# AdaLN + mLSTM + mixture-of-experts kernel: fp32 weight remainders and one memset moved from VectorE to GpSimd, one cast from ScalarE to VectorE

## The chip, the cores and the metric

The kernel runs on one core of a Trainium2 chip. The metric is the device time of one launch in microseconds (us), as the median of several runs. Below, DVE is VectorE, ACT is ScalarE, POOL is GpSimd, PE is TensorE and SP is SyncE.

## The reference, cut to what matters

```python
h = layernorm(x) * (1 + ca) + sa                  # x: 8 rows of 512 tokens, 128 wide
x = x + ga * mlstm(h, ...)                        # RMS norm, q/k/v, gates, 64-wide heads, output projection
h = layernorm(x) * (1 + cb) + sb
logits = h @ Wr + br                              # 8 experts, the best 2 of them, softmax over the 2
hid = relu(einsum('th,ehf->etf', h, W1) + b1)     # all 8 experts, 256 hidden each
y = einsum('etf,efh->eth', hid, W2) + b2
x = x + gb * einsum('te,eth->th', gate, y)
```

sa, ca, ga, sb, cb and gb come from silu(c) @ wmod, per batch row. The time scan of the mLSTM is computed as masked score matrices.

## The kernel before, in words

The eight batch rows (512 tokens each) go through a software pipeline. `body(b, ...)` is written once per engine; each call runs the experts of row b, the end of the mLSTM chain, the second norm and the routing of row b+1, and the start of the chain (first norm, q/k/v, gates, scores) of row b+2, and it loads statistics for row b+3. It goes through steps t = 3 to 18, and every engine has its own list of what it does in each step, so the order on each engine is the order of the program text; there is no scheduler. The first call, `body(-2)`, has no experts and only starts row 0; `body(-1)` starts row 1, ends the chain of row 0, and begins row 0's experts in its last steps (t of 16 and more). Then come five turns of a loop and three last turns. In `body(-2)` and `body(-1)` PE fills its time with dummy matmuls (`keep_busy`, L943) while it waits for the chain.

Each expert matmul is made in three fp32r products: high weight by high input, low weight by high input, high weight by low input. So every weight W1, W2 (128 x 2048 fp32 elements each) is split once, ahead of the first expert:
- the high part, `w1_hi` and `w2_hi`, is a cast on ACT (L491, L493), in `body(-2)` at t = 7; each signals s_whi
- the low part, `w1_lo` and `w2_lo`, is raw minus high. DVE's `weights_lo(n, q)` (L623 to L628) does a quarter of one weight per call, 128 x 512 elements. The four quarters of W1 are in `body(-2)` at t = 10, 11, 12, 13 (L788), those of W2 in `body(-1)` at t = 4, 8, 9, 10 (L790). Each signals s_wlo, and PE waits for 8 of them ahead of its first expert matmul (L957)
- the bias b2 is split by DVE's `b2_parts` (L613), in `body(-2)` at t = 10: two memsets, two casts of 8 x 128, one subtraction

Two more tensors are prepared once. `gateT` (128 x 4096) is set to zero by DVE as its first instruction (L558), and later gets the gates of each row. `sel_r` (128 x 1024, fp32r) is the selection matrix by which PE spreads a gate over the partitions (L1004). POOL builds it as `sel` in the space of `ew` (L428 to L434), and ACT casts it to `sel_r` in `body(-2)` at t = 13 (L496). Both signal s_sel. ACT waits for s_sel to be 2 ahead of its first write of `ew` (L525), PE ahead of `body(-1)` (L1032).

The chain of one row, whose steps the prediction names: DVE takes statistics (L548, L554); POOL's `norm` makes var_eps, xn, rstd, xn (L393 to L403); PE transposes; ACT makes hT; PE, ACT and DVE make kk and qq (L884, L482, L673); POOL takes the RMS power (L412); DVE squares, inverts and copies it (L680, L681, L682), then makes zo, zg, zp, vs (L722 to L737); then `b2_parts` and, at t = 11, a_col (L743). PE transposes a_col (L910), DVE scans it to m_row (L747), PE spreads it (L921), DVE masks it to mb (L750), ACT makes the weights ew (L457, L459), DVE multiplies by the scores (L636), PE multiplies by v (L936), and DVE normalises (L795 to L800, L646, L691).

Of the kernel before, what the change touches and what calls it, by code (L numbers as in the profile page):

```python
# [5 lines left out]
def adaln_mlstm_moe_kernel(  # L6
# [42 lines left out]
    ALU = mybir.AluOpType  # L49
# [31 lines left out]
    with ctx:  # L81
# [282 lines left out]
        def _(pool):  # L364
# [40 lines left out]
            def body(b, end, start, ahead, live):  # L405
                m1, m2 = b + 1, b + 2
                for t in range(LAG, N + LAG):
# [12 lines left out]
                    if live(t - 1) and (t - 1) % N in pool_steps(live):  # L420
# [12 lines left out]
            g.affine_select(out=sel, in_=sel, compare_op=ALU.not_equal, fill=1.0, base=-LO,  # L433
                            pattern=[[-1, E], [0, P]], channel_multiplier=1).then_inc(s_sel0, 1)  # L434
            body(-2, False, True, True, lambda n: False)
            body(-1, True, True, True, lambda n: n >= N)
            with pool.Fori(0, B - 3) as b:
                body(b, True, True, True, lambda n: True)
# [2 lines left out]
        @block.scalar  # L441
        def _(act):
            a = nc.scalar
            act.dma_start(small_rows[R_WF:R_NORM, :], wf_w).then_inc(s_small, 16)
            act.dma_start(small_rows[R_NORM:R_END, :], norm_w.rearrange("(a n) -> a n", a=1)).then_inc(s_small, 16)
            act.dma_start(qk_raw[0:DH, :], Wq).then_inc(s_wqko, 16)
            act.dma_start(qk_raw[DH:2 * DH, :], Wk).then_inc(s_wqko, 16)

            act.wait_ge(s_cols, 1)
            a.activation(tanh_c[:, :], cols[:, R_C:R_C + B], ACT.Tanh, scale=0.5).then_inc(s_tanhc, 1)  # L450

            act.wait_ge(s_mods, 1)
            act.wait_ge(s_dve0, 3)

            def weights(p, j):

                last = a.activation(ew[:, START[j]:START[j] + P], mb[:, j, :], ACT.Exp, bias=a_col[:, j:j + 1], scale=-1.0)  # L457
                if j < NT - 1:
                    last = a.activation(ew[:, START[j] + P:START[j] + WIDTH[j]], bB[:, P * (j + 1):T],  # L459
                                        ACT.Exp, bias=a_col[:, j:j + 1], scale=-1.0)  # L460
                last.then_inc(s_E, 1)

            def body(b, end, start, ahead, live, weights_hi=False):
                m1, m2 = b + 1, b + 2
                for t in range(LAG, N + LAG):
                    if live(t):

                        n = t % N
                        act.wait_ge(s_up, b * N + (t + 1))
                        a.activation(hid[n % 4][:, :], up_bank[n % 2][:, :], ACT.Relu,  # L470
                                     bias=cols[:, R_B1 + n:R_B1 + n + 1]).then_inc(s_hid, 1)
                    if t == 10 and end:
                        a.activation(row(h2_hi, m1), bC[:, :], ACT.Identity, bias=mods[:, 3, bass.ds(m1, 1)],
                                     scale=mods[:, 4, bass.ds(m1, 1)]).then_inc(s_h2hi, 1)
                    if t == N - 1 and end:

                        act.wait_ge(s_gT, m1 + 1)
                        a.activation(row(gateT, m1)[0:E, :], gate_bank[0][0:E, :], ACT.Copy).then_inc(s_ghi, 1)
                    if t == 7 and start:

                        act.wait_ge(s_qk, m2 + 1)
                        a.activation(kk[DH:2 * DH, :], bB[DH:2 * DH, :], ACT.Copy)  # L482
                        a.activation(qq[0:DH, :], bB[0:DH, :], ACT.Copy).then_inc(s_qkT, 1)
                    if live(t - 1):

                        k = (t - 1) % 4
                        act.wait_ge(s_hg, b * N + t)
                        a.activation(hg_hi[k][:, :], hg[k][:, :], ACT.Copy).then_inc(s_hghi, 1)  # L488
                    if weights_hi and t == 7:
                        act.wait_ge(s_w1, 16)  # L490
                        a.activation(w1_hi[:, :, :], w1_raw[:, :, :], ACT.Copy).then_inc(s_whi, 1)  # L491
                        act.wait_ge(s_w2, 16)
                        a.activation(w2_hi[:, :, :, :], w2_raw[:, :, :, :], ACT.Copy).then_inc(s_whi, 1)  # L493
                    if weights_hi and t == 13:
                        act.wait_ge(s_sel0, 3)
                        a.activation(sel_r[:, :, :], sel, ACT.Copy).then_inc(s_sel, 1)  # L496
                    if t == 4 and end:
                        act.wait_ge(s_hhT, m1 + 1)
                        a.activation(hhT[:, :], bB[0:DH, :], ACT.Copy).then_inc(s_hhc, 1)
                    if t == 5 and start:  # L500

                        act.wait_ge(s_xT, m2 + 1)
                        a.activation(hT[:, :], bA[:, :], ACT.Identity, bias=mods[:, 0, bass.ds(m2, 1)],
                                     scale=mods[:, 1, bass.ds(m2, 1)]).then_inc(s_hT, 1)
                    if t == 6 and start:
                        a.activation(sq[:, :], bA[:, :], ACT.Square, bias=mods[:, 0, bass.ds(m2, 1)],
                                     scale=mods[:, 1, bass.ds(m2, 1)]).then_inc(s_sq, 1)
                    if t == 8 and start:

                        a.activation(h_ga[:, :], hT[:, :], ACT.Copy, scale=mods[:, 2, bass.ds(m2, 1)]).then_inc(s_hga, 1)  # L510
                    if t == 9 and end:

                        act.wait_ge(s_x2T, m1 + 1)
                        a.activation(h2T[:, :], bC[:, :], ACT.Identity, bias=mods[:, 3, bass.ds(m1, 1)],
                                     scale=mods[:, 4, bass.ds(m1, 1)]).then_inc(s_h2, 1)
                    if t == 10 and start:
                        act.wait_ge(s_zo, m2 + 1)
                        a.activation(th[:, :, :], zo[:, :, :], ACT.Tanh, scale=0.5).then_inc(s_th, 1)
                    if t == 12 and end:

                        act.wait_ge(s_td, m1 + 1)
                        a.activation(top_e2[:, :], top_d[:, :], ACT.Exp).then_inc(s_te, 1)
                    if start and t in (14, 15, 16):
                        if t == 14 and weights_hi:
                            act.wait_ge(s_sel, 2)  # L525
                        if t == 14:
                            act.wait_ge(s_mask, m2 + 1)
                        if t == 16:
                            weights(m2, 3)
                        weights(m2, t - 14)  # L530

                if live(N - 1):
                    act.wait_ge(s_dn, b * N + N)
                    a.activation(y_sb[:, :], y_bank[:, :], ACT.Copy, scale=mods[:, 5, bass.ds(b, 1)]).then_inc(s_ysb, 1)

            body(-2, False, True, True, lambda n: False, weights_hi=True)
            body(-1, True, True, True, lambda n: n >= N)
            with act.Fori(0, B - 3) as b:
                body(b, True, True, True, lambda n: True)
            last_turns(body)  # L540

        @block.vector
        def _(dve):
# [10 lines left out]
                    last = v.bn_aggr(mv[k][:, j, :], stats[k][:, j, :])  # L554
                last.then_inc(s_mv[k], 1)


            v.memset(gateT[:, :].bitcast(fp32), 0.0).then_inc(s_sel, 1)  # L558

            dve.wait_ge(s_colsT, 1)  # L560
            v.tensor_copy(cols[:, :], bank[0][:, 0:R_END]).then_inc(s_cols, 1)
# [49 lines left out]
                                           ALU.mult, ALU.mult).then_inc(s_wga, 1)  # L611

            def b2_parts():  # L613
                v.memset(b2_hi[:, :].bitcast(fp32), 0.0)
                v.memset(b2_lo[:, :].bitcast(fp32), 0.0).then_inc(s_b2z, 1)
                dve.wait_ge(s_b2z, 1)
                dve.wait_ge(s_b2, 32)
                v.tensor_copy(b2_hi[0:E, :], b2_raw[0:E, :])
                v.tensor_copy(b2_hi[LO:LO + E, :], b2_raw[LO:LO + E, :]).then_inc(s_b2h, 1)
                dve.wait_ge(s_b2h, 1)  # L620
                v.tensor_tensor(b2_lo[0:E, :], b2_raw[0:E, :], b2_hi[0:E, :].bitcast(fp32), ALU.subtract).then_inc(s_b2l, 1)

            def weights_lo(n, q):  # L623

                raw, hi, lo = ((w1_raw, w1_hi, w1_lo), (w2_raw, w2_hi, w2_lo))[n]
                dve.wait_ge(s_whi, n + 1)
                v.tensor_tensor(lo[:, 2 * q:2 * q + 2], raw[:, 2 * q:2 * q + 2], hi[:, 2 * q:2 * q + 2].bitcast(fp32),
                                ALU.subtract).then_inc(s_wlo, 1)  # L628

            def scores_times_weights(m, j):  # L630

# [6 lines left out]
            def body(b, end, start, ahead, live, first=False):  # L638
# [124 lines left out]
                for t in range(LAG, N + LAG):  # L763
# [21 lines left out]
                        row_weights()  # L785
                    if first and t == 10:
                        b2_parts()
                    if first and t in (10, 11, 12, 13):  # L788
                        weights_lo(0, t - 10)
                    if end and not live(0) and t in (4, 8, 9, 10):  # L790
                        weights_lo(1, (4, 8, 9, 10).index(t))
                if start:

                    dve.wait_ge(s_pv, m2 + 1)
# [25 lines left out]
        def _(pe):  # L820
# [124 lines left out]
            def body(b, end, start, ahead, live, first=False, opening=False):  # L945
                for t in range(LAG, N + LAG):
# [4 lines left out]
                    if live(t):  # L951
# [2 lines left out]
                        e, u = divmod(n, NU)  # L954
                        own = b if t < N else b + 1
                        if opening and t == N:
                            pe.wait_ge(s_wlo, 8)  # L957
                            pe.wait_ge(s_h2lo, 1)
                        if t == N and not opening:
                            wait_apart(pe, s_h2lo, own + 1)  # L960
# [102 lines left out]
```

## Time and profile before

| | us |
|---|---|
| three runs | 374.16, 376.42, 377.16 |
| their median | 376.42 |
| the profiled execution, as timed | 374.16 |
| the span in its profile | 372.3 |

The span runs from the first to the last instruction in the trace. The profile's times are counted from the start of the span. The profiled execution is the fastest of the three. Outside the span lie 374.16 - 372.3 = 1.9 us.

### The profile page before, as it was taken

Reading aid. Unit: us, or ns where it says so; the run is one execution under the profiler, and the core shown is the slowest. Engines: PE = TensorE matmul, PEld = TensorE weight load, DVE = VectorE, ACT = ScalarE, POOL = GpSimd, SP = SyncE. Lnnn points to the kernel's source line nnn. Section 1 sums busy time; section 2 is a strip of 40 time slices with the busy share of each in tenths; the row PEclk is TensorE's granted clock in tenths of the full one; section 3 lists DMA queues with packets and bytes.
Section 4 is the critical chain, followed back from the end, with each engine's and each line's share of the span. In section 5 each row is a group of like instructions: output and inputs, shape, how many; then the busy total and the mean of one; then the engine's idle time right before and its main releaser. Section 6 shows DMA issues by size and latency. Waiting matters only on the chain.

```text
span 372.3 us, 6049 instructions
## 1 busy us (share of the span) xinstructions
PE 338.4 (91%) x1744; PEld 271.0 (73%) x1744; DVE 278.2 (75%) x794; ACT 228.4 (61%) x413; POOL 173.9 (47%) x177
## 2 busy tenths in 40 slices
PE   2989789998999899998999899998999899878995
PEld 2868658786878578786878588876877688656883
DVE  7676677897679867886689866896679866675664
ACT  1444326774768575874769385865677485655783
POOL 6911801584437641783447542773307550573240
PEclk9999989998999989998999989998999999998998
DMA  4850000000000000000000000000000000000000
GB/s 123 248 149 0 1 2 1 3 0 2 1 28 0 0 0 28 0 0 0 0 28 0 0 0 28 0 0 0 27 3 0 0 4 28 0 0 2 28 2 28
DMA packets 8965, 7.10 MB, mean 19 GB/s; under 512 B 1195, under 2 KB 7510, under 8 KB 8950
## 3 DMA queue, kind: packets, MB, share of 16 engines
q1 hardware_dynamic: 8722, 6.78, 6.3%
q8 instruction: 8, 0.13, 0.2%
q10 hardware_dynamic: 164, 0.07, 0.1%
q0 software_dynamic: 64, 0.07, 0.1%
q14 instruction: 7, 0.06, 0.1%
HBM read 4.82 MB, written 2.10 MB: 19 GB/s over the span
## 4 chain that ended last, share of the span: by engine, by line
PE 61%; DVE 23%; issue 5%; ACT 4%; POOL 3%; DMA 1%; SPq 1%; DVEq 0%; POOLq 0%; ACTq 0%
PE bank L966 7%; PE bank L968 6%; PE bank L967 6%; PE bank L994 6%; PE bank L984 6%; PE bank L985 5%; PE bank L936 5%; PE bank L1004 4%; DVE hg L769 3%; PE bank L921 2%; PE bank L869 2%; DVE m_row L747 2%; DVE hg_lo L780 2%; DVE top_d L658 2%; DVE zo L722 2%
## 5 line engine op out<-in xcount | busy, mean ns | idle before, releaser
L424 POOL TENSOR_TENSOR hg_lo<-hg,hg_hi 128x512 fp32r<-128x512 f32 x69 | 88.8, 1288 | 90.2 <-ACT hg_hi L488 90.2
L470 ACT ACTIVATE hid<-bank,cols 128x512 f32<-128x512 f32 x128 | 87.3, 682 | 69.8 <-PE bank L968 69.6
L769 DVE TENSOR_TENSOR hg<-hid,bank 128x512 f32<-128x512 f32 x128 | 86.7, 681 | 53.4 <-PE bank L1004 31.8
L488 ACT ACTIVATE hg_hi<-hg 128x512 fp32r<-128x512 f32 x128 | 79.5, 621 | 9.0 <-DVE hg L769 8.8
L966 PE MATMUL bank<-h_hi,w_hi 128*128 (+1 forms) x128 | 58.9, 460 | 0.0
L994 PE MATMUL bank<-hg_lo,w_hi 128*128 128x512 f32 x128 | 52.6, 411 | 1.0 <-DVE hg_lo L780 0.8
L984 PE MATMUL bank<-hg_hi,w_hi 128*128 128x512 f32 x128 | 52.6, 411 | 0.0
L985 PE MATMUL bank<-hg_hi,w_lo 128*128 128x512 f32 x128 | 51.9, 406 | 0.0
L967 PE MATMUL bank<-h_hi,w_lo 128*128 (+1 forms) x128 | 51.6, 403 | 0.0
L968 PE MATMUL bank<-h_lo,w_hi 128*128 (+1 forms) x128 | 51.3, 401 | 0.0
L393 POOL TENSOR_SCALAR var_eps<-mv 128x4 f32<-128x4 f32 x16 | 4.7, 296 | 85.0 <-DVE mv L554 85.0
L780 DVE TENSOR_TENSOR hg_lo<-hg,hg_hi 128x512 fp32r<-128x512 f32 x59 | 44.0, 747 | 0.5
L966 PEld LDWEIGHTS bank<-h_hi,w_hi 128*128 128x128 f32 x128 | 24.8, 194 | 9.5 <-issue 6.0
L994 PEld LDWEIGHTS bank<-hg_lo,w_hi 128*128 128x128 f32 x128 | 24.8, 194 | 9.3 <-DVE hg_lo L780 3.5
L984 PEld LDWEIGHTS bank<-hg_hi,w_hi 128*128 128x128 f32 x128 | 24.7, 193 | 6.1 <-ACT hg_hi L488 0.4
L968 PEld LDWEIGHTS bank<-h_lo,w_hi 128*128 128x128 f32 x128 | 24.7, 193 | 5.9
L985 PEld LDWEIGHTS bank<-hg_hi,w_lo 128*128 128x128 f32 x128 | 24.8, 194 | 5.4
L967 PEld LDWEIGHTS bank<-h_hi,w_lo 128*128 128x128 f32 x128 | 24.9, 195 | 4.1 <-issue 1.4
L1004 PE MATMUL bank<-gateT,sel_r 128*128 (+1 forms) x64 | 26.9, 421 | 0.9 <-DVE gateT L773 0.9
L403 POOL TENSOR_TENSOR xn<-xn,rstd 128x512 f32<-128x512 f32 x16 | 19.4, 1212 | 2.5 <-POOL rstd L400 1.7
L636 DVE TENSOR_TENSOR ew<-ew,bank 128x512 f32<-128x512 f32 (+3 forms) x32 | 15.3, 486 | 5.7 <-ACT ew L459 5.1
L400 POOL TENSOR_TENSOR rstd<-var_eps,minus_half 128x4 f32<-128x4 f32 x16 | 19.5, 1221 | 0.0
(161 smaller groups left out, 594.2 us busy)
## 6 DMA issues: line engine op xcount, KB each, us to landing
out_dram<-x_all SPq DMA_DIRECT2D x8, 256.0 KB, 2.3
w_raw<-in_L_ffn_W_dram SPq DMA_DIRECT2D x1, 1024.0 KB, 8.9
x_all<-in_L_attn_x_dram SPq DMA_DIRECT2D x2, 256.0 KB, 4.1
wmod_sb<-in_L_wmod_dram SPq DMA_DIRECT2D x1, 384.0 KB, 4.7
vo_raw<-in_L_attn_Wv_dram POOLq DMA_DIRECT2D x1, 32.0 KB, 2.3
qk_raw<-in_L_attn_Wq_dram ACTq DMA_DIRECT2D x1, 32.0 KB, 2.8
vo_raw<-in_L_attn_Wo_dram POOLq DMA_DIRECT2D x1, 32.0 KB, 3.5
qk_raw<-in_L_attn_Wk_dram ACTq DMA_DIRECT2D x1, 32.0 KB, 3.1
```

Source lines behind the costliest of these rows:

```text
L424: g.tensor_tensor(hg_lo[k][:, :], hg[k][:, :], hg_hi[k][:, :].bitcast(fp32), ALU.subtract).then_inc(s_lo_pool, 1)
L470: a.activation(hid[n % 4][:, :], up_bank[n % 2][:, :], ACT.Relu, bias=cols[:, R_B1 + n:R_B1 + n + 1]).then_inc(s_hid, 1)
L488: a.activation(hg_hi[k][:, :], hg[k][:, :], ACT.Copy).then_inc(s_hghi, 1)
L769: v.tensor_tensor(hg[k][:, :], hid[k][:, :], gate_bank[n // NU % 2][:, :], ALU.mult).then_inc(s_hg, 1)
L780: v.tensor_tensor(hg_lo[k][:, :], hg[k][:, :], hg_hi[k][:, :].bitcast(fp32), ALU.subtract).then_inc(s_lo_dve, 1)
L966: t_.matmul(dst, w_hi, hx, start=True, stop=False)
L967: t_.matmul(dst, w_lo, hx, start=False, stop=False)
L968: t_.matmul(dst, w_hi, hl, start=False, stop=True).then_inc(s_up, 1)
L984: t_.matmul(y_bank[:, :], w_hi, hg_hi[k][:, :], start=n == 0, stop=False)
L985: t_.matmul(y_bank[:, :], w_lo, hg_hi[k][:, :], start=False, stop=False)
L994: t_.matmul(y_bank[:, :], w_hi, hg_lo[k][:, :], start=False, stop=n == N - 1).then_inc(s_dn, 1)
L1004: t_.matmul(gate_bank[e % 2][:, :], sel_r[:, e, :], row(gateT, own), start=True, stop=True).then_inc(s_gb, 1)
```

## The change

Four things move. (1) DVE's memset of `gateT` becomes POOL's, behind POOL's `body(-2)`. (2) DVE's eight quarter subtractions for `w1_lo` and `w2_lo` become two whole ones of 128 x 2048 on POOL, right behind that memset and ahead of POOL's `body(-1)`. (3) The cast to `sel_r` moves from ACT (t = 13) to DVE, to the front of `b2_parts` (t = 10). (4) The counts follow: PE waits for s_wlo of 2 instead of 8, and ACT's wait for s_sel goes.

```diff
--- before.py
+++ after.py
@@ -433,6 +433,12 @@
             g.affine_select(out=sel, in_=sel, compare_op=ALU.not_equal, fill=1.0, base=-LO,
                             pattern=[[-1, E], [0, P]], channel_multiplier=1).then_inc(s_sel0, 1)
             body(-2, False, True, True, lambda n: False)
+
+            g.memset(gateT[:, :].bitcast(fp32), 0.0).then_inc(s_sel, 1)
+            pool.wait_ge(s_whi, 1)
+            g.tensor_tensor(w1_lo[:, :, :], w1_raw[:, :, :], w1_hi[:, :, :].bitcast(fp32), ALU.subtract).then_inc(s_wlo, 1)
+            pool.wait_ge(s_whi, 2)
+            g.tensor_tensor(w2_lo[:, :, :, :], w2_raw[:, :, :, :], w2_hi[:, :, :, :].bitcast(fp32), ALU.subtract).then_inc(s_wlo, 1)
             body(-1, True, True, True, lambda n: n >= N)
             with pool.Fori(0, B - 3) as b:
                 body(b, True, True, True, lambda n: True)
@@ -491,9 +497,6 @@
                         a.activation(w1_hi[:, :, :], w1_raw[:, :, :], ACT.Copy).then_inc(s_whi, 1)
                         act.wait_ge(s_w2, 16)
                         a.activation(w2_hi[:, :, :, :], w2_raw[:, :, :, :], ACT.Copy).then_inc(s_whi, 1)
-                    if weights_hi and t == 13:
-                        act.wait_ge(s_sel0, 3)
-                        a.activation(sel_r[:, :, :], sel, ACT.Copy).then_inc(s_sel, 1)
                     if t == 4 and end:
                         act.wait_ge(s_hhT, m1 + 1)
                         a.activation(hhT[:, :], bB[0:DH, :], ACT.Copy).then_inc(s_hhc, 1)
@@ -521,8 +524,6 @@
                         act.wait_ge(s_td, m1 + 1)
                         a.activation(top_e2[:, :], top_d[:, :], ACT.Exp).then_inc(s_te, 1)
                     if start and t in (14, 15, 16):
-                        if t == 14 and weights_hi:
-                            act.wait_ge(s_sel, 2)
                         if t == 14:
                             act.wait_ge(s_mask, m2 + 1)
                         if t == 16:
@@ -554,8 +555,6 @@
                     last = v.bn_aggr(mv[k][:, j, :], stats[k][:, j, :])
                 last.then_inc(s_mv[k], 1)
 
-
-            v.memset(gateT[:, :].bitcast(fp32), 0.0).then_inc(s_sel, 1)
 
             dve.wait_ge(s_colsT, 1)
             v.tensor_copy(cols[:, :], bank[0][:, 0:R_END]).then_inc(s_cols, 1)
@@ -611,6 +610,8 @@
                                            ALU.mult, ALU.mult).then_inc(s_wga, 1)
 
             def b2_parts():
+                dve.wait_ge(s_sel0, 3)
+                v.tensor_copy(sel_r[:, :, :], sel).then_inc(s_sel, 1)
                 v.memset(b2_hi[:, :].bitcast(fp32), 0.0)
                 v.memset(b2_lo[:, :].bitcast(fp32), 0.0).then_inc(s_b2z, 1)
                 dve.wait_ge(s_b2z, 1)
@@ -619,13 +620,6 @@
                 v.tensor_copy(b2_hi[LO:LO + E, :], b2_raw[LO:LO + E, :]).then_inc(s_b2h, 1)
                 dve.wait_ge(s_b2h, 1)
                 v.tensor_tensor(b2_lo[0:E, :], b2_raw[0:E, :], b2_hi[0:E, :].bitcast(fp32), ALU.subtract).then_inc(s_b2l, 1)
-
-            def weights_lo(n, q):
-
-                raw, hi, lo = ((w1_raw, w1_hi, w1_lo), (w2_raw, w2_hi, w2_lo))[n]
-                dve.wait_ge(s_whi, n + 1)
-                v.tensor_tensor(lo[:, 2 * q:2 * q + 2], raw[:, 2 * q:2 * q + 2], hi[:, 2 * q:2 * q + 2].bitcast(fp32),
-                                ALU.subtract).then_inc(s_wlo, 1)
 
             def scores_times_weights(m, j):
 
@@ -785,10 +779,6 @@
                         row_weights()
                     if first and t == 10:
                         b2_parts()
-                    if first and t in (10, 11, 12, 13):
-                        weights_lo(0, t - 10)
-                    if end and not live(0) and t in (4, 8, 9, 10):
-                        weights_lo(1, (4, 8, 9, 10).index(t))
                 if start:
 
                     dve.wait_ge(s_pv, m2 + 1)
@@ -954,7 +944,7 @@
                         e, u = divmod(n, NU)
                         own = b if t < N else b + 1
                         if opening and t == N:
-                            pe.wait_ge(s_wlo, 8)
+                            pe.wait_ge(s_wlo, 2)
                             pe.wait_ge(s_h2lo, 1)
                         if t == N and not opening:
                             wait_apart(pe, s_h2lo, own + 1)
```

## Rows read from the trace of the kernel before

**Rows 1.** Page: busy us by engine (share of the span, instructions), then the chain's shares.
```profile
PE 338.4 (91%) x1744; PEld 271.0 (73%) x1744; DVE 278.2 (75%) x794; ACT 228.4 (61%) x413; POOL 173.9 (47%) x177
...
PE 61%; DVE 23%; issue 5%; ACT 4%; POOL 3%; DMA 1%; SPq 1%; DVEq 0%; POOLq 0%; ACTq 0%
```

**Rows 2.** Stages: us, busy PE, PEld, DVE, ACT, POOL, PEclk, DMA share, GB/s.
```profile
23.00:35.00 12.00, 10.39 (x78) 8.81 (x77) 9.25 (x22) 2.36 (x7) 0.00 (x0) 1.00 0.03 7
49.00:51.00 2.00, 1.67 (x7) 1.23 (x7) 1.59 (x15) 0.20 (x1) 0.00 (x0) 0.50 0.00 0
```

**Rows 3.** Chain that ended last, rows of `body(-2)`: start us, us, what.
```profile
18.46 1.20 POOL rms L412
...
23.00 0.60 DVE w_lo L627
23.60 0.08 DVE a_col L743
```

**Rows 4.** DVE in order of time: start us, us, line, what; idle time in brackets.
```profile
1.73 3.47 DVE L558 MEMSET gateT<- 128x4096 f32 x1 [1.73 <-PEq L1052]
...
7.36 1.04 DVE L573 TENSOR_SCALAR wvzo<-cols 128x2 f32<-128x2 f32 x1
...
11.81 0.95 DVE L594 TENSOR_TENSOR mods<-sign_g,mag_g 128x8 f32<-128x8 f32 x1
...
19.84 0.14 DVE L682 COPY vs<-rms 128x4 f32<-128x4 f32 x1
...
21.36 0.17 DVE L733 TENSOR_TENSOR_SCAN zp<-ones,zg 128x3 f32<-128x3 f32 x1
...
21.90 0.17 DVE L614 MEMSET b_hi<- 128x128 f32 x1
...
67.96 1.14 DVE L780 TENSOR_TENSOR hg_lo<-hg,hg_hi 128x512 fp32r<-128x512 f32 x1
```

**Rows 5.** POOL in order of time, same columns.
```profile
7.34 1.04 POOL L397 TENSOR_TENSOR xn<-x_all,mv 128x512 f32<-128x512 f32 x1
...
11.61 1.14 POOL L430 TENSOR_SCALAR_AFFINE_SELECT ew<-ew 128x1024 f32<-128x1024 f32 x1
...
35.71 0.50 POOL L393 TENSOR_SCALAR var_eps<-mv 128x4 f32<-128x4 f32 x1 [16.06 <-DVE mv L554]
...
67.51 1.04 POOL L397 TENSOR_TENSOR xn<-x_all,mv 128x512 f32<-128x512 f32 x1
68.51 1.49 POOL L400 TENSOR_TENSOR rstd<-var_eps,minus_half 128x4 f32<-128x4 f32 x1
```

**Rows 6.** POOL groups by shape: count, busy us, mean ns, idle before.
```profile
L424 POOL TENSOR_TENSOR hg_lo<-hg,hg_hi 128x512 fp32r<-128x512 f32 x69 | 88.8, 1288 | 90.2 <-ACT hg_hi L488 90.2
...
L397 POOL TENSOR_TENSOR xn<-x_all,mv 128x512 f32<-128x512 f32 x16 | 16.7, 1042 | 0.2
...
L428 POOL MEMSET ew<- 128x1024 f32 x1 | 1.0, 952 | 0.0
```

**Rows 7.** DVE group by shape, same columns.
```profile
L677 DVE CAST qz<-qq 64x512 fp32r<-64x512 f32 x8 | 3.7, 464 | 0.2
```

**Rows 8.** DVE, `body(-1)`, in order of time.
```profile
41.84 0.69 DVE L627 TENSOR_TENSOR w_lo<-w_raw,w_hi 128x512 fp32r<-128x512 f32 x1
...
47.37 1.28 DVE L627 TENSOR_TENSOR w_lo<-w_raw,w_hi 128x512 fp32r<-128x512 f32 x2
...
49.14 0.14 DVE L743 TENSOR_TENSOR a_col<-zg,bank 128x4 f32<-128x4 f32 x1
```

**Rows 9.** POOL, `body(-1)`, in order of time.
```profile
41.99 1.44 POOL L403 TENSOR_TENSOR xn<-xn,rstd 128x512 f32<-128x512 f32 x1
```

**Rows 10.** PE in order of time.
```profile
7.87 2.70 PE L833 MATMUL bank<-silu_c,wmod_sb 128*128 128x8 f32 x12 [1.01 <-DMA wmod_sb<-in_L_wmod_dram]
...
23.72 0.60 PE L910 MATMUL bank<-ident,a_col 128*1 128x128 f32 x4 [0.59 <-DVE a_col L743]
...
49.33 1.01 PE L910 MATMUL bank<-ident,a_col 128*1 128x128 f32 x4 [0.68 <-DVE a_col L743]
```

## The prediction

> **What bounds the kernel now.** I read the busy shares first, then the chain that ended last, then the stages. Over the whole span PE is busy 338.4 of 372.3 us and carries 61% of the chain, DVE 23%, POOL 3% [rows 1]. That average hides two regimes. From about 55 us on the expert matmuls keep PE full and nothing in the diff acts there: the moved work is all one-time work. Before 55 us PE is busy too, but partly with its dummy matmuls; what sets the time there is the latency of one row's chain, in which DVE, POOL, ACT and PE take turns. So a microsecond added to that chain before PE's first expert matmul is a microsecond at the end. Two pieces of the moved work stand on this chain: in `body(-2)` the first quarter of w1_lo, 23.00 to 23.60, straight ahead of a_col [rows 3], and in `body(-1)` two quarters of w2_lo, 47.37 for 1.28, ahead of the a_col at 49.14 [rows 8]. POOL looks free for the work: it does nothing from 23 to 35 us [rows 2], its idle time ahead of the norm at 35.71 being 16.06 [rows 5].
>
> **How DVE and POOL disturb each other.** This decides the change, so it is read first. Four places show one engine held until the other's instruction ends:
> - DVE's L573 handles 128x2 elements and takes 1.04, from 7.36 to 8.40 [rows 4]; POOL's xn runs 7.34 to 8.38 [rows 5].
> - DVE's L594 handles 128x8 and takes 0.95, until 12.76 [rows 4]; POOL's affine_select runs 11.61 to 12.75 [rows 5].
> - DVE's hg_lo at 67.96 takes 1.14 [rows 4] while POOL's xn runs 67.51 to 68.55; then POOL's rstd, whose record starts at 68.51, takes 1.49 [rows 5] and has waited for DVE in its turn. So where DVE already waits, it goes ahead of POOL's next instruction.
> - POOL's xn at 41.99 takes 1.44 against 1.04 for L397 [rows 6, 9], beside DVE's w_lo at 41.84 [rows 8].
> The held DVE instructions either read two SBUF tensors (L594, L780) or copy or scale within SBUF (L573). Instructions with one operand from PSUM show nothing of the kind. In the new order the DVE instructions of the held kinds behind POOL's new work are the copy L682, the scan zp L733, the cast to sel_r, the two casts of b2_hi and the subtraction b2_lo. DVE works in order, so each holds all behind it, a_col included; PE, which needs a_col for L910, and ACT's exponentials wait in their turn.
>
> **POOL's new work.** Its `body(-2)` ends with L412, at 18.46 + 1.20 = 19.66 [rows 3]. Then come:
> - memset of gateT, 128x4096: POOL's memset of 1024 took 0.952 [rows 6], so at most 3.8, and DVE's own of this very size took 3.47 [rows 4]. I take 3.45: 19.65 to 23.1.
> - w1_lo and w2_lo, 128x2048 each. The nearest row is hg_lo, 128x512 with two full SBUF inputs, 1.288; a cheaper one is xn L397, 1.042 [rows 6]. Four times these is 5.15 and 4.17. With about 0.2 of each being fixed cost, 4 x 1.09 + 0.2 = 4.5 each. Both high parts have been cast before, so POOL doesn't wait for ACT.
> In all 12.5 us, which ends near 33, before the norm of 35.71 would need POOL. Counted in POOL's time alone the move is free.
>
> The Trainium skill (GPSIMD Engine Reference, 3.1 Elementwise — side-by-side cycle accounting) states 4497 ns for a GpSimd tensor_tensor of N = 2048 in fp32; the sum by it would be the same, and no row here shows that size.
>
> **The chain of row 0, in `body(-2)`.** L682 comes at 19.84, after the memset has begun. If a memset that only writes holds a copy, L682 waits until 23.1; zp, 1.52 behind L682 (19.84 to 21.36) [rows 4], is due at 24.6 but w1_lo has had the port since 23.15, so it goes at 27.7. w2_lo follows and runs to about 32.3; the cast to sel_r waits for that. The cast itself: qz, 64x512, takes 0.464, less than one column per cycle would [rows 7], so about 0.65 for 1024 columns; at w_lo's pace, 0.69 for 512 [rows 8], it would be 1.3. Then the old b2 work: from 21.90 [rows 4] to 23.60 [rows 3] less w_lo's 0.60 is 1.1. a_col at 32.3 + 0.65 + 1.1 = 34.0, against 23.60: +10.4.
> If the memset holds only the cast, zp and vs run as before and the cast, due at 21.9, goes at 23.1; w1_lo then takes 23.8 to 28.3 and holds the cast of b2_hi; w2_lo slips in while DVE waits for its own semaphore ahead of b2_lo, 28.7 to 33.2; a_col at 33.5: +9.9.
> The two come out alike, because in both POOL's 12.5 us are run off before a_col. I take +10.2, with 9.2 to 12.3 from the bounds: the pair of subtractions 0.7 shorter under the second case, or 1.3 longer and the cast 0.6 longer over the first.
>
> The rule that weighs most: the rows show waits of 0.4 to 1.0 us only, since no POOL instruction in them is much longer than that. The Trainium skill (SBUF — State Buffer, Who interferes with whom) says that the two share one port pair which the first to issue holds "for the whole instruction", and that two SBUF inputs contend only with a GpSimd instruction that reads. By this rule the waits are as long as the new instructions, and the sum is the +10.2 above; by waits of the length in the rows it would be about +2. That every one of the four waits ends within 0.02 to 0.06 of the other's end speaks for the rule.
>
> **PE's clock.** In `body(-1)` a thin stretch of PE is followed by a granted clock of 0.50 from 49 to 51 [rows 2], the 1.2 GHz level, and L910 takes 1.01 there against 0.60 in `body(-2)` [rows 10]. With PE idle for up to 10 us in `body(-2)` I expect the same after it: L910 +0.4, and about as much again on the score and spreading matmuls: +1.0, bounds 0 (the clock holds) and +3 (it also catches the 20 small matmuls of L936).
>
> **`body(-1)`.** The two quarters at 47.37 no longer stand before a_col. They cost 1.2 on DVE, but PE had waited only 0.68 for a_col when L910 began [rows 10], and its own matmuls ahead of that stay, so L910 moves by 0.7; POOL's xn at 41.99 loses its 0.4. Together -1.1, bounds -0.4 and -2.0 (if the clock no longer drops at 49 as well). The quarter at 41.84 stood beside POOL's work and gives no more than this 0.4; the three later quarters of w1_lo in `body(-2)` lay beside PE and ACT and give nothing.
>
> **The rest.** The memset at the start kept DVE until 5.20 [rows 4], but PE's modulation matmuls at 7.87 wait for the load of wmod_sb [rows 10], not for what DVE makes: 0. It may shift POOL against DVE by 0.1 to 0.2, and whether L594 comes before or after the affine_select is worth its 0.8 of waiting for, or one more affine_select of 1.14 against. ACT's sel_r cast lay in idle time: 0, whatever it took. The fewer semaphore counts: 0. ACT's lost wait is covered by the mask wait that stands behind the cast on DVE.
>
> **Sum.** 374.16 (span 372.3 and 1.9 around it) + 10.2 + 1.0 - 1.1 = 384.3 us against the profiled execution, which is 2.26 under the median of its three runs. Carried to the median it would be 386.5. I take the middle, 385.
>
> **The rivals.**
> - One subtraction only lies in the way (19%). The memset holds neither L682 nor the cast, so DVE gets through to b2_lo before or during w1_lo, or b2_lo gets in ahead of w2_lo. For it: rows show a waiting DVE going first. Against: a semaphore wait separates b2_lo from the casts. a_col comes at 28.0 to 29.1, +4.4 to +5.5, then +0.7 for the clock and -1.1: 379, on either base 378 to 381.
> - The other side (12%): the hold doesn't last as long as the instruction, because long POOL instructions let DVE in piecewise. Deciding point: zp or the b2 casts take under 1.5 us each. Then `body(-2)` costs 0.65 for the cast less 0.60 for w_lo, plus waits of 0 to 2, and `body(-1)` gives 1.1: 373 to 376, not slower. POOL being empty from 23 to 35 speaks for it, the four rows against.
> - More than forecast (7%): the clock stays low into the experts, or L594 loses its race too: 389 or more.
> - That the change is hidden because row 0's chain doesn't bind would give 375 as well; the chain passes through a_col of `body(-2)` [rows 3], so I give it nothing of its own.
>
> **How the numbers follow.** The forecast has 62%, with a range of its own from 382 to 388. The rival of 379 is taken in, so the range is 378.5 to 389. A change of 1% is about what a measurement can tell here, 372.7 to 380.2 around 376.42. Slower by more: the forecast, the high case and half of the 379 case, 0.78. Within 1%: the other half and most of the 12%, 0.19. Faster: 0.03.
>
> **What would show it.** POOL: the memset from 19.7 for 3.4 to 3.5, two subtractions of 4.2 to 5.2 each. DVE: among L682, L733, the cast to sel_r and `b2_parts` two or three records that last some microseconds and end with POOL's. a_col of row 0 at 33 to 34.5. PE idle ahead of L910 for 8 to 10 us, with a lower granted clock after it. In `body(-1)` no w_lo, and from a_col of row 0 to that of row 1 about the 25.5 of before (the clock +1.0, the rest -1.1). From the first expert matmul on, the same rows as before, later. It is wrong if the long records are absent, or if a_col is late and the end isn't.

## The result, and the profile after

The changed kernel took 384.66 us as the median of six runs (383.62 to 387.99), the kernel before 376.59 beside it. The ratio is 1.0267, with a 95% interval of 1.0217 to 1.0317: slower by 2.7%, which of 376.6 is 10.1 us; the two medians alone differ by 8.1. The changed kernel has fifteen executions on record, from 383.62 to 389.55 us, and a ratio compares the fast ones only, without those that the chip ran in its slower state. The forecast was 385.0.

PE's work and the chain's shares are nearly those of before [rows 1], stretched over a span of 385.9 us.

```profile
PE 343.8 (89%) x1744; PEld 275.5 (71%) x1744; DVE 281.8 (73%) x786; ACT 227.7 (59%) x412; POOL 185.6 (48%) x180
...
PE 61%; DVE 23%; issue 6%; ACT 3%; POOL 3%; DMA 1%; SPq 1%; DVEq 0%; POOLq 0%
```

The prologue changed. These are DVE's records of row 0's chain (start us, us, line, what), with den of row 0 and a_col of row 1 behind them; they answer to [rows 4] and [rows 8]:

```profile
20.63 0.16 DVE L674 TENSOR_TENSOR rms<-rms 128x4 f32<-128x4 f32 x1 [0.90 <-POOL rms L412]
20.71 0.17 DVE L675 RECIPROCAL rms_inv<-rms 128x4 f32<-128x4 f32 x1
20.80 3.28 DVE L676 COPY vs<-rms 128x4 f32<-128x4 f32 x1
20.84 3.24 DVE L716 SCALAR_TENSOR_TENSOR zo<-bank,rms,bo_bc 128x64 f32<-128x64 f32 x4
21.61 2.70 DVE L722 SCALAR_TENSOR_TENSOR zg<-bank,rms,zb_bc 128x2 f32<-128x2 f32 x4
24.85 3.69 DVE L727 TENSOR_TENSOR_SCAN zp<-ones,zg 128x3 f32<-128x3 f32 x1 [0.53 <-DVE zg L722]
28.46 0.47 DVE L731 TENSOR_TENSOR vs<-bank,rms 128x128 f32<-128x128 f32 x2
28.85 4.67 DVE L614 CAST sel_r<-ew 128x1024 fp32r<-128x1024 f32 x1
...
34.53 0.14 DVE L737 TENSOR_TENSOR a_col<-zg,bank 128x4 f32<-128x4 f32 x1
...
47.68 0.16 DVE L785 TENSOR_TENSOR den<-bank,rms_inv 128x4 f32<-128x4 f32 x1 [2.17 <-PE bank L926]
...
62.45 0.16 DVE L737 TENSOR_TENSOR a_col<-zg,bank 128x4 f32<-128x4 f32 x1
```

and POOL's beside them, where it had nothing to do before [rows 5]:

```profile
19.41 1.19 POOL L412 TENSOR_TENSOR rms<-ms_eps,minus_half 128x4 f32<-128x4 f32 x1
20.55 3.51 POOL L437 MEMSET gateT<- 128x4096 f32 x1
24.02 4.49 POOL L439 TENSOR_TENSOR w_lo<-w_raw,w_hi 128x2048 fp32r<-128x2048 f32 x1
28.48 4.50 POOL L441 TENSOR_TENSOR w_lo<-w_raw,w_hi 128x2048 fp32r<-128x2048 f32 x1
```

Read the ends. POOL's memset ends at 20.55 + 3.51 = 24.06, and the copy L676, 4 elements per partition, at 24.08. w1_lo ends at 28.51, and the scan zp, 3 elements, at 28.54. w2_lo ends at 32.98, and the cast to sel_r at 33.52, 0.54 behind, which is most of its own 0.68. Three instructions of DVE that need about one microsecond together take 3.28, 3.69 and 4.67. The instructions zo and zg, whose large operand is in PSUM, stand behind the copy. Their records begin beside it at the usual distance, but none of the eight ends before the copy does: zo's last ends at 24.08 with it, zg's at 24.31.

PE in order of time, and stages (us, busy PE, PEld, DVE, ACT, POOL, PEclk, DMA share, GB/s):

```profile
34.73 1.01 PE L900 MATMUL bank<-ident,a_col 128*1 128x128 f32 x4 [3.66 <-DVE a_col L737]
...
37.37 2.07 PE L911 MATMUL bank<-m_row,ones 1*128 1x512 f32 x2
...
68.42 0.45 PE L956 MATMUL bank<-h_hi,w_hi 128*128 128x512 f32 x1
```

```profile
24.00:29.00 5.00, 0.02 (x1) 0.02 (x1) 4.46 (x13) 0.42 (x1) 5.00 (x3) 0.58 0.00 2
...
34.00:43.00 9.00, 8.28 (x28) 6.09 (x29) 3.93 (x9) 2.36 (x7) 0.00 (x0) 0.50 0.01 2
48.00:58.00 10.00, 8.71 (x66) 7.44 (x65) 5.90 (x25) 3.72 (x6) 7.08 (x9) 1.00 0.00 1
```

PE is idle from 24 to 29, where the granted clock averages 0.58, and from 34 to 43, when PE works again, it is 0.50, the 1.2 GHz level: L900 takes 1.01 as the a_col transposes did in the low-clock stretch of before [rows 10], and the two matmuls of L911 take 2.07, where before they took 1.09.

To compare executions, the way from the squaring of rms to the first expert matmul can be cut at three DVE instructions. All numbers are differences of start times in one profiled execution per kernel. The last column is span minus the start of the first expert matmul; it is 316.2 to 318.1 throughout, so nearly all that the kernels differ by lies ahead of that.

| kernel | rms squared at | to a_col 0 | to den 0 | to a_col 1 | to first expert matmul | rest of the span |
|---|---|---|---|---|---|---|
| before | 19.68 | 3.85 | 9.45 | 16.16 | 5.60 | 317.6 |
| changed | 20.63 | 13.90 | 13.15 | 14.77 | 5.97 | 317.5 |
| subtractions in quarters | 21.09 | 11.29 | 13.28 | 14.78 | 5.93 | 317.5 |
| changed, subtractions behind a_col | 20.56 | 6.40 | 9.88 | 14.77 | 4.87 | 317.3 |
| changed, more dummies | 20.69 | 13.95 | 9.39 | 15.15 | 8.35 | 318.1 |
| changed, copy with two inputs | 19.32 | 13.09 | 11.98 | 14.77 | 4.87 | 317.5 |
| subtractions only | 20.08 | 11.96 | 11.06 | 14.77 | 4.87 | 317.5 |
| subtractions only, behind a_col | 19.73 | 3.25 | 9.44 | 14.77 | 7.15 | 317.2 |
| memset only | 20.88 | 6.37 | 10.21 | 16.15 | 7.39 | 316.4 |
| cast only | 20.86 | 4.44 | 9.39 | 16.16 | 5.72 | 317.5 |
| subtractions behind a_col, dummies in `body(-1)` | 21.18 | 5.60 | 9.45 | 14.77 | 5.33 | 317.3 |
| all edits, POOL behind a_col | 20.65 | 4.27 | 10.17 | 16.27 | 7.73 | 316.2 |

The first column differs by up to 1.9 us between executions. The 0.95 by which the changed kernel starts later than the one before is two waits of the kind of [rows 4] instead of one, L589 and L593 beside POOL's two affine_selects:

```profile
11.65 0.84 DVE L589 TENSOR_SCALAR sign_g<-sign_g 128x16 f32<-128x16 f32 x1
...
12.67 1.05 DVE L593 TENSOR_TENSOR mods<-sign_g,mag_g 128x8 f32<-128x8 f32 x1
```

Two such waits stand in six of the seven profiles without DVE's memset at the start, where the first affine_select begins at 11.3 to 11.5, and in two of the five with it, where it begins at 11.6. So the change doesn't decide this by itself, but it may make the second wait likelier; one profile per kernel can't tell. In some profiles (quarters; subtractions behind a_col with dummies) PE's matmuls of this stretch are slow as well.

### The profile page after: what moved, and what is told of

It reads as the page before. It is cut to its first block, busy times and chain, and to the rows that moved or that the text cites. A ratio compares the mean times of both kernels' runs of the same rounds, so it can differ in the third digit from the quotient of the medians.

```text
span 385.9 us, 6042 instructions
## 1 busy us (share of the span) xinstructions
PE 343.8 (89%) x1744; PEld 275.5 (71%) x1744; DVE 281.8 (73%) x786; ACT 227.7 (59%) x412; POOL 185.6 (48%) x180
## 4 chain that ended last, share of the span: by engine, by line
PE 61%; DVE 23%; issue 6%; ACT 3%; POOL 3%; DMA 1%; SPq 1%; DVEq 0%; POOLq 0%
PE bank L956 7%; PE bank L958 6%; PE bank L957 6%; PE bank L984 5%; PE bank L974 5%; PE bank L975 5%; PE bank L926 5%; PE bank L994 3%; DVE hg L763 3%; PE bank L911 3%; PE bank L859 2%; PE bank L933 2%; DVE hg_lo L774 2%; DVE top_d L652 2%; DVE m_row L741 2%
## 5 line engine op out<-in xcount | busy, mean ns | idle before, releaser
L463 ACT ACTIVATE ew<-mb,a_col 128x128 f32<-128x128 f32 x32 | 11.7, 389 | 20.5 <-DVE mb L744 20.5
L933 PEld LDWEIGHTS bank<-ones,ident 128*128 128x128 f32 x108 | 19.3, 253 | 4.7 <-issue 4.2
L933 PE MATMUL bank<-ones,ident 128*128 128x128 f32 x108 | 21.7, 349 | 0.0
```

The costliest lines, as they stand in the source:

```text
L933: t_.matmul(bank[3][:, 0:P], ident[:, :], ones[:, :], start=True, stop=True)
```

## The experiments

**The two subtractions in quarters.** The same work on POOL in instructions of a quarter of the size.

```diff
-g.tensor_tensor(w1_lo[:, :, :], w1_raw[:, :, :], w1_hi[:, :, :].bitcast(fp32), ALU.subtract).then_inc(s_wlo, 1)
...
+for n, (lo, raw, hi) in enumerate(((w1_lo, w1_raw, w1_hi), (w2_lo, w2_raw, w2_hi))):
+    pool.wait_ge(s_whi, n + 1)
+    for q in range(0, 8, 2):
+        g.tensor_tensor(lo[:, q:q + 2], raw[:, q:q + 2], hi[:, q:q + 2].bitcast(fp32), ALU.subtract).then_inc(s_wlo, 1)
```

> The changed kernel with the two subtractions on POOL cut into eight of 128x512. Theory of the held port (each held DVE instruction waits for the end of the one POOL instruction in front of it): POOL does the same work, 9 to 10.3 us, but the scan zp, the cast to sel_r, the b2_hi cast and b2_lo wait 1.3 us each at most; the copy still waits 3.3 us for the memset. a_col of row 0 at about 29.7 instead of 34.5, the end about 5 to 6 us earlier, 379. Rival (POOL's whole work has to be run off before a_col, or DVE and POOL share bandwidth, whatever the size of the pieces): a_col stays at 33 to 35, 384 to 385.

Measured: 385.46 us, ratio to before 1.0248 (1.0121 to 1.0375). DVE's records:

```profile
25.80 1.19 DVE L727 TENSOR_TENSOR_SCAN zp<-ones,zg 128x3 f32<-128x3 f32 x1 [0.54 <-DVE zg L722]
...
27.31 1.44 DVE L614 CAST sel_r<-ew 128x1024 fp32r<-128x1024 f32 x1
...
29.06 0.88 DVE L619 CAST b_hi<-b_raw 8x128 fp32r<-8x128 f32 x1
29.96 1.21 DVE L620 CAST b_hi<-b_raw 8x128 fp32r<-8x128 f32 x1
31.20 1.25 DVE L622 TENSOR_TENSOR b_lo<-b_raw,b_hi 8x128 fp32r<-8x128 f32 x1
```

```profile
24.49 10.32 POOL L441 TENSOR_TENSOR w_lo<-w_raw,w_hi 128x512 fp32r<-128x512 f32 x8
```

Behind the copy no record is longer than 1.44, where 3.69 and 4.67 stood: the wait ends with the one POOL instruction in front. But now zp, the cast, both b2_hi casts and b2_lo wait once each, so a_col comes 11.29 us behind the squaring, against 13.90, and not at the 9 or so I expected; I had not counted the second b2_hi cast as held. About 0.5 of the 11.29 is something else: in this profile PE's matmuls were slow early (the projection of row 0 took 2.07, against 1.13 in the changed kernel), zo began only at 23.90, and zg ended 0.71 behind the copy instead of 0.23. POOL's eight pieces run until 34.81, 2.4 us past a_col, so POOL's work doesn't have to be run off before a_col, as the rival would have it. The total didn't fall measurably. Pieces shorten each wait and raise their number.

**The copy with two inputs.**

```diff
-v.tensor_copy(vs[:, :, DH], rms[:, :])
+v.tensor_tensor(vs[:, :, DH], rms[:, :], rms[:, :], ALU.max)
```

> The changed kernel with the copy of rms into vs written as the maximum of rms and rms, so with two SBUF inputs instead of a copy. If a POOL instruction that only writes holds copies and casts but not two-input instructions: this record takes 0.16 instead of 3.28 us and zp isn't held either, but then the cast to sel_r waits to 24, the b2_hi cast for w1_lo to 28.5 and b2_lo for w2_lo to 33: a_col still at 33.5 to 34.5 and the total within 1 us of the changed kernel. Rival (the hold is the same for all kinds): the record stays at 3.3. Rival (the copy's wait is the root of the loss): 3 us faster.

Measured: 383.37 us, ratio 1.0227 (1.0109 to 1.0344). DVE, then POOL:

```profile
19.49 0.13 DVE L676 TENSOR_TENSOR vs<-rms 128x4 f32<-128x4 f32 x1
...
21.44 0.17 DVE L727 TENSOR_TENSOR_SCAN zp<-ones,zg 128x3 f32<-128x3 f32 x1 [0.54 <-DVE zg L722]
...
21.91 1.38 DVE L614 CAST sel_r<-ew 128x1024 fp32r<-128x1024 f32 x1
...
23.61 4.11 DVE L619 CAST b_hi<-b_raw 8x128 fp32r<-8x128 f32 x1
27.73 4.44 DVE L620 CAST b_hi<-b_raw 8x128 fp32r<-8x128 f32 x1
```

```profile
19.24 3.51 POOL L437 MEMSET gateT<- 128x4096 f32 x1
22.72 4.92 POOL L439 TENSOR_TENSOR w_lo<-w_raw,w_hi 128x2048 fp32r<-128x2048 f32 x1
```

The maximum takes 0.13 in the middle of the memset, and zp 0.17. The cast, which starts at 21.91, ends at 23.29, behind the memset's end at 22.75; w1_lo took 4.92 here instead of 4.49, waiting for the cast in its turn. Then the two b2_hi casts take 4.11 and 4.44. So the memset, which only writes, holds the copy and the cast, not the two-input instructions, and with one wait removed the next instructions take over: a_col 13.09 behind the squaring instead of 13.90. The Trainium skill (SBUF — State Buffer, Who interferes with whom) says that two SBUF inputs contend with a GpSimd instruction that reads, not with one that only writes; the trace agrees. Two details missed: w2_lo held the second b2_hi cast, not b2_lo, since POOL came in between two casts with no wait between them; and a_col stood at 32.41, ahead of the expected 33.5, because this execution's chain started at 19.32 instead of 20.63.

**Only the subtractions.** The memset goes back to DVE's front and the cast to ACT.

```diff
-g.memset(gateT[:, :].bitcast(fp32), 0.0).then_inc(s_sel, 1)
...
+v.memset(gateT[:, :].bitcast(fp32), 0.0).then_inc(s_sel, 1)
...
+if weights_hi and t == 13:
+    act.wait_ge(s_sel0, 3)
+    a.activation(sel_r[:, :, :], sel, ACT.Copy).then_inc(s_sel, 1)
```

> Only the two subtractions on POOL; the memset of gateT is DVE's first instruction again and the cast to sel_r is ACT's. Held port: w1_lo starts on POOL at 19.7 to 20, before zp (21.4), which waits to about 24.2; w2_lo follows, and the b2_hi cast waits for its end at 28.8; a_col at about 30, against 23.6 before and 34.5 in the changed kernel; total 379 to 381. Rival (the memset and the cast carry the loss): near 376 or less.

Measured: 383.27 us, ratio 1.0219 (1.0138 to 1.0301). I had the kind of harm, but the place was wrong and the total 2 us over what I expected. DVE, then POOL:

```profile
20.08 4.47 DVE L677 TENSOR_TENSOR rms<-rms 128x4 f32<-128x4 f32 x1 [0.90 <-POOL rms L412]
24.47 0.16 DVE L678 RECIPROCAL rms_inv<-rms 128x4 f32<-128x4 f32 x1
24.56 4.45 DVE L679 COPY vs<-rms 128x4 f32<-128x4 f32 x1
```

```profile
20.02 4.50 POOL L438 TENSOR_TENSOR w_lo<-w_raw,w_hi 128x2048 fp32r<-128x2048 f32 x1
24.49 4.48 POOL L440 TENSOR_TENSOR w_lo<-w_raw,w_hi 128x2048 fp32r<-128x2048 f32 x1
```

w1_lo had started 0.06 us ahead of the squaring of rms, a two-input instruction, and held it for 4.47; the reciprocal passed, w2_lo started, and the copy waited 4.45. a_col is 11.96 behind the squaring's start: two whole subtractions again, 2 us more than I expected. The subtractions alone bring most of the loss, 2.2% against 2.7%, and the two intervals overlap.

**Only the memset**, from DVE's front to POOL behind `body(-2)`, in the kernel before.

```diff
-v.memset(gateT[:, :].bitcast(fp32), 0.0).then_inc(s_sel, 1)
...
+g.memset(gateT[:, :].bitcast(fp32), 0.0).then_inc(s_sel, 1)
```

> The kernel before with only the memset of gateT moved to POOL. Held port: the copy L682 waits to about 23.2 (3.3 us), nothing else is held longer; a_col at 26.9 or, if the early shift of POOL against DVE costs its 0.95 again, at 27.9: total 379.5 to 381. Rival (a memset that only writes holds nothing, or the copy isn't on the path): 376.5.

Measured: 379.37 us, ratio 1.0065 (1.0029 to 1.0101), so about 2.5 us, under the 3 to 4.5 expected.

```profile
21.05 3.29 DVE L682 COPY vs<-rms 128x4 f32<-128x4 f32 x1
```

The copy took 3.29 instead of 0.14, yet a_col is only 2.52 later, because zo and zg were through almost at once when the copy was.

**Only the cast**, from ACT at t = 13 to the front of DVE's `b2_parts`, in the kernel before.

```diff
-a.activation(sel_r[:, :, :], sel, ACT.Copy).then_inc(s_sel, 1)
...
+v.tensor_copy(sel_r[:, :, :], sel).then_inc(s_sel, 1)
```

> The kernel before with only the cast to sel_r moved from ACT to DVE. POOL is idle there, so the cast takes its own 0.65 to 0.7 us and a_col is later by that: 377, within 1 us of before. Rival (a cast of fp32 to fp32r runs at one column per cycle on DVE): 1.2 us and 377.5.

Measured: 377.17 us, ratio 1.0005 (0.9962 to 1.0047). The cast took 0.68, and a_col came 0.59 later: no measurable cost.

**The subtractions behind a_col.** All else as in the changed kernel.

```diff
+pool.wait_ge(s_a, 1)
 pool.wait_ge(s_whi, 1)
```

> The changed kernel with POOL waiting for a_col of row 0 before its two whole subtractions. Held port: the copy waits 3.3 us for the memset, zp, the cast and b2_parts wait for nothing, a_col at about 28; the subtractions run 28 to 37 beside DVE instructions with one SBUF operand and slow none of them; 377 to 378. Rival (POOL's work beside DVE costs wherever it lies before the experts): 384 to 385.

Measured: 376.78 us, ratio 1.0026 (0.9969 to 1.0083). POOL, then DVE:

```profile
20.49 3.50 POOL L437 MEMSET gateT<- 128x4096 f32 x1
27.18 4.54 POOL L440 TENSOR_TENSOR w_lo<-w_raw,w_hi 128x2048 fp32r<-128x2048 f32 x1 [3.19 <-DVE a_col L738]
```

```profile
25.27 0.68 DVE L615 CAST sel_r<-ew 128x1024 fp32r<-128x1024 f32 x1
...
26.96 0.14 DVE L738 TENSOR_TENSOR a_col<-zg,bank 128x4 f32<-128x4 f32 x1
```

The copy still waits for the memset (3.29), but the cast takes its own 0.68, a_col is 6.40 behind the squaring, and the subtractions, 4.54 each, now lie beside DVE instructions with a PSUM operand, which take what they took before. With the same POOL work in the same kernel, begun some 3 us later on POOL (27.18 instead of 24.02), the total is that of before; the wait for the memset is still in it. PE's idle stretch is shorter too, and a_col to den is 9.88 instead of 13.15.

**All edits, POOL's three behind a_col.**

```diff
+pool.wait_ge(s_a, 1)
 g.memset(gateT[:, :].bitcast(fp32), 0.0).then_inc(s_sel, 1)
```

> The changed kernel with all of its edits kept, and POOL waiting for a_col of row 0 ahead of the memset and both subtractions. Held port: copy, zp, cast and b2_parts wait for nothing, a_col 3.8 us behind the squaring of rms instead of 13.9; POOL runs 24 to 36.5; total 374 to 375.5, 10 us under the changed kernel. Rival (POOL's work costs beside whatever DVE does, or delays the norm of 36 us): 378 or more.

Measured: 377.33 us, ratio 1.0015 (0.9982 to 1.0049): 2.5% under the changed kernel by the two ratios, but 2 us over what I expected. a_col is where it should be, but 12.5 us of POOL work now reach one held instruction further on. DVE, then POOL:

```profile
35.96 1.94 DVE L686 TENSOR_TENSOR hh<-uh,rden 128x256 f32<-128x256 f32 x1
```

```profile
33.10 4.51 POOL L442 TENSOR_TENSOR w_lo<-w_raw,w_hi 128x2048 fp32r<-128x2048 f32 x1
```

hh reads two SBUF tensors and waits until w2_lo ends at 37.61: 1.94 instead of the 0.42 of its peers. That 1.5 stands in the table, from den 0 to a_col 1, 16.27 instead of 14.77. The way from there to the first expert matmul is 7.73, with a granted clock of 0.50 from 52 to 59; in the kernels where the clock stays at 1.00 there it is 4.87.

**Only the subtractions, behind a_col.** The edits of "only the subtractions" and of the gate together.

```diff
+pool.wait_ge(s_a, 1)
 pool.wait_ge(s_whi, 1)
```

> Only the two subtractions on POOL, and they wait for a_col of row 0. Held port: no DVE instruction waits longer than in the kernel before, a_col at 23.0 (0.6 earlier, w_lo gone), the second row's a_col 1 us earlier again: 1.5 us less than before, 374.5 to 375.5. Rival (the work costs wherever it lies): 380 or more.

Measured: 373.51 us beside 378.15 for before; ratio 0.9916 (0.9878 to 0.9953): 0.8% faster than before, a small difference whose interval excludes 1, and faster than the changed kernel. a_col is 0.60 earlier than before and the stretch to the second a_col 1.39 shorter: the gain that moving the work was good for, without the waits. In the two profiled executions 1.55 of it is lost again behind the second a_col, and the spans differ by 0.8 only; how the 3 us of the ratio are made up isn't shown.

**PE's clock, in `body(-2)`.**

```diff
-keep_busy(2)
+keep_busy({11: 31, 12: 20}.get(t, 2) if first else 2)
```

> The changed kernel with 31 and 20 dummy matmuls instead of 2 and 2 on PE ahead of steps 11 and 12 of body(-2), where PE sat idle. If the low granted clock is what the last 3 to 4 us come from: a_col stays at 34.5, a_col to den of row 0 falls from 13.2 to 9.5 us, the total to about 381. Rival (the clock costs nothing, all of the loss is DVE's waiting): 384 to 385, and a_col to den stays.

Measured: 385.88 us, ratio 1.0269 (1.0153 to 1.0385). DVE's a_col, den and next a_col, then the stages:

```profile
34.64 0.14 DVE L737 TENSOR_TENSOR a_col<-zg,bank 128x4 f32<-128x4 f32 x1
...
44.03 0.16 DVE L785 TENSOR_TENSOR den<-bank,rms_inv 128x4 f32<-128x4 f32 x1 [1.35 <-PE bank L926]
...
59.18 0.16 DVE L737 TENSOR_TENSOR a_col<-zg,bank 128x4 f32<-128x4 f32 x1 [0.51 <-PE bank L896]
```

```profile
22.00:34.00 12.00, 11.18 (x100) 10.98 (x99) 11.42 (x16) 0.42 (x1) 11.09 (x3) 1.00 0.04 12
34.00:44.00 10.00, 8.54 (x63) 7.10 (x61) 5.65 (x12) 2.36 (x7) 0.00 (x0) 1.00 0.01 2
...
58.00:62.00 4.00, 3.85 (x16) 3.31 (x17) 2.27 (x17) 0.21 (x1) 0.00 (x0) 0.53 0.00 0
62.00:66.00 4.00, 4.00 (x12) 2.11 (x12) 1.92 (x10) 0.47 (x2) 0.00 (x0) 0.50 0.02 4
```

The clock stays at 1.00 and a_col to den falls from 13.15 to 9.39, as expected. The total doesn't follow: row 1's chain has the low clock for longer, 0.53 and 0.50 from 58 to 66, where the changed kernel has 1.00 from 58 to 62 and 0.57 from 62 to 66, and the way from a_col 1 to the first expert matmul takes 8.35 instead of 5.97. The low clock did cost 3.8 us where it lay, but most of it was lost again later. Whether the added dummies brought on the longer low stretch isn't shown, with one profile of each.

**PE's clock, in `body(-1)`.** On top of "only the subtractions, behind a_col", whose profile shows the same fall behind a stretch in which PE was busy for 5.38 of 8 us (such a stretch isn't always followed by it: in the changed kernel with the subtractions behind a_col PE was busy for 2.59 us from 48 to 52, and the clock stayed at 1.00 up to 56):

```profile
40.00:48.00 8.00, 5.38 (x43) 4.65 (x42) 5.36 (x32) 1.97 (x4) 4.55 (x5) 1.00 0.01 2
50.00:54.00 4.00, 4.00 (x12) 2.17 (x11) 1.72 (x5) 1.25 (x3) 0.00 (x0) 0.50 0.00 0
```

```diff
-keep_busy(2)
+keep_busy({9: 5, 11: 5, 12: 4}.get(t, 2) if opening else 2)
```

> The kernel with only the subtractions moved and gated behind a_col, with 5, 5 and 4 dummy matmuls instead of 2 ahead of steps 9, 11 and 12 of body(-1). In the gated kernel's profile the way from row 1's a_col to the first expert matmul took 7.15 us with a granted clock under 1, in others at full clock 4.87. If the clock's dip in body(-1) is what costs the 2.3: the way falls to 4.9 and the total to about 371.5. Rival (the dummies stand in the chain's way, or the dip only moves to a later place): 373.5 or more.

Measured: 373.39 us, ratio 0.9926 (0.9892 to 0.996). The last way took 5.33 instead of 7.15, but the total is that of the kernel without the dummies, 373.51. Its profiled execution lost time elsewhere: from 15 to 22 us, in `body(-2)`, PE's matmuls took about twice their usual time (the projection of row 0 2.07, of row 1 1.02) and a_col came 5.60 behind the squaring instead of 3.25. The granted clock is given as 1.00 there, so what slowed them is open, and so is whether the added dummies are worth anything. The profile of the quarters has the same slow matmuls there, without these dummies.

## Why the prediction was right, and where it was not

- **The regime.** Right: from the first expert matmul to the end all kernels take 316.2 to 318.1 us, whatever was moved.
- **The held port.** Right in mechanism and length. The first of the two cases came: copy, zp, cast. POOL's three instructions took 3.51, 4.49 and 4.50, where 3.45, 4.5 and 4.5 were forecast. (The Trainium skill, GPSIMD Engine Reference, 3.1 Elementwise — side-by-side cycle accounting, states 4497 ns for this size; the trace agrees.) Each wait lasts until the new instruction ends, some 3.1, 3.5 and 4.0 us here, not the 1 us of the rows of before; the sum by waits of that length fell with it. The experiments show it by kind of instruction (copy against two inputs) and by size (quarters); a later place removes the waits. One reading behind it was too neat: of the four waits of before only those of L573 and L594 end within 0.02 of the other's end. L780 and the xn of 41.99 end by their own length later, less 0.13 to 0.14, as the sel_r cast does here.
- **a_col of row 0.** +10.2 forecast; measured +10.05 from the squaring of rms, and another 0.95 from a late start of the chain. That is the race of L594 and the affine_selects, which the sum had at nothing and which was named beside it.
- **What waits behind a held instruction.** Not quite: "each holds all behind it" is true of when zo and zg end, but they don't then need their full time: zg ended 0.23 behind the copy, where before it ended 1.27 behind it. So by itself the memset cost 2.5 and not 3.1. In the changed kernel that was worth nothing, since zp then waited for w1_lo anyway.
- **PE's clock.** Mechanism right, size off. The term of +1.0, bounds 0 to +3, measured +3.7 in the profiled execution (13.15 against 9.45), above its upper bound: the low level lasted through the scores and the spreading, not for L910 and a few matmuls more. What the term left out is PE's dummies, which stand in the chain too: the two groups of eight ahead of L926 took 2.02 and 1.87, where before they took 1.10 and 1.05, and L926 began at 45.29, 0.97 after DVE's last ew was ready; before it began 0.13 after it. L926 itself, the twenty small matmuls of the upper bound, took 2.35 as before. That a_col of row 0 to that of row 1 would stay at about 25.5 missed with it: 27.9. The added dummies show what it is, since with them the clock stays up and 3.76 come back at that place.
- **`body(-1)`.** -1.1 forecast, -1.39 measured up to the second a_col, and 0.37 lost again behind it.
- **The sum.** The profiled execution's span is 13.6 us longer, of which 10.05 lie between the squaring and a_col, 3.7 are the clock's, 0.95 the start's, less 1.0 in `body(-1)`. It lies near the top of the six runs. The forecast difference was 10.1 for a profiled pair; the medians gave 8.1, the ratio 10.1. That 385.0 came so near is in part luck, with errors that offset each other: the clock's term was 2.7 too small and the late start was left out for this execution, and the kernel before was itself profiled in its fastest run. How often each kernel pays for the low clock was not taken apart run by run.
- **The rivals.** One subtraction only in the way (379) didn't come; a hold shorter than the instruction is excluded. Of the high case L594's race did come, but the clock was up again at the experts, and the median stayed under 389. The gain that the other side counted on is real: it appears as soon as POOL's work starts behind a_col.

## What to carry to other kernels

An idle POOL isn't free for work beside a latency chain on DVE: look at which DVE instructions copy, cast or scale within SBUF or read two SBUF tensors while POOL's new instruction runs, and count a wait up to POOL's whole instruction for each (for those with two SBUF inputs only where POOL's instruction reads: beside the memset one took 0.13, beside a subtraction 4.47). A start signal that puts the same work beside DVE instructions with PSUM operands took the 2.7% away (ratios to before 1.0026 and 1.0015), and with the memset and the cast left where they were it made the kernel 0.8% faster than before. After removing one wait, look for the next held instruction before counting the gain: neither the changed copy nor the smaller pieces gained what the wait they removed seemed worth.

## What the runs showed of the hardware that I had not expected

- Eight DVE instructions with a PSUM operand stood behind a copy of 4 elements that waited 3.28 us for a POOL memset. Seven of their records begin before the copy's end and none ends before it; the last, zg, ended 0.23 us behind it, against 1.27 without the wait.
- POOL's subtraction got in between two casts of DVE with no wait between them: 4.11 for the first, 4.44 for the second. In the changed kernel w2_lo's record starts at 28.48, before the waiting zp ended at 28.54, and zp isn't held again; a waiting DVE instruction goes ahead of POOL's next, the one behind it may not.
- With PE's idle stretch filled, the granted clock stayed at 1.00 there, and in that profile the low stretch in row 1's chain was longer: L911 took 2.07 there, against 1.12 for row 1 in the changed kernel.
